# Projecting the first chunk's keys from unsplit f32 operands in a decoder layer on one core

## Chip, cores and metric

The kernel runs on one core of a Trainium2 chip. The metric is device time in microseconds, the median of the runs of one kernel; lower is better.

## What is computed

The reference is one decoder layer over `x` of shape (8, 128, 512): a self-attention over the batch axis at every position, a cross-attention of 32 query heads and 8 key/value heads on a context `ctx` of the same shape, and a mixture of three experts, each followed by a residual and a layer norm. Cut to what matters here:

```python
q = jnp.transpose(x, (2, 0, 1))                      # 512 positions, (8, 128) each
prob = jax.nn.softmax(jnp.einsum('lnc,lmc->lnm', q, q) / scale, axis=-1)
x = _layernorm(x + x + jnp.transpose(jnp.einsum('lnm,lmc->lnc', prob, q), (1, 2, 0)))
...
k = rmsnorm((ctx @ k_proj_w.T).reshape(B, KV, 8, 128).transpose(0, 2, 1, 3), k_norm_w)
v = (ctx @ v_proj_w.T).reshape(B, KV, 8, 128).transpose(0, 2, 1, 3)
attn = softmax(q @ k.T * scale + mask)
x = _layernorm(x + (attn @ v) @ o_proj_w.T)
x = _layernorm(x + experts(x))
```

## The kernel before, in words

The program is written out by hand: each of the five engines has one block of code, executed in the order in which it is written, and semaphores order the engines against each other. SP issues the DMAs.

Most matrix products are made at f32 accuracy from two parts of each operand: a high part in the type f32r (`hi`) and the rest (`lo` = raw − hi). A product is three matmuls, hi·hi, hi·lo and lo·hi, each 128 x 128 weights by 512 columns. A few products, as those of the self-attention, are made by one matmul on plain f32 operands; each of those stands in the trace as two records ("x8" for four).

The change is in the first stage, about the first 80 us, in which the self-attention and the keys are made side by side. The context comes in 8 chunks of 128 tokens. For chunk `i` and each half of the 1,024 key columns, `keys(i, half)` (L1458, through `project`, L1445) makes 4 x 3 matmuls into one PSUM bank. It needs the chunk in two parts and the key weights Wk in two parts:

- POOL splits the chunks: `split_ctx(i)` (L575) is two TENSOR_TENSOR instructions, hi (L571) and lo (L573).
- ACT copies the eight 256 KB pieces of Wk to the high part (`split_kv`, L745), DVE subtracts for the low part (`split_kv`, L995). The low part is written over the raw piece: `wk_lo` and `wk_raw` are the same memory.

From the keys, ACT sums the squares (`square_keys`, L765), DVE makes means (`key_means`, L1008), POOL takes the power −1/2 (`keys_rsqrt`, L564), DVE scales into `k_raw` (`norm_keys`, L1016), PE transposes (`turn_keys`, L1477) and ACT saves to `k_t` (`save_keys`, L774). The next but one `keys` may overwrite a bank once `norm_keys` has read it.

The self-attention runs in 8 steps between them. PE makes the scores of step `i` (`self_scores`, L1486), DVE masks and reduces them (`self_scores`, L1024 to L1030), ACT takes the exponential (`self_exp`, L757), DVE makes and transposes the probabilities (`self_probs`, L1035 to L1044), PE multiplies (`messages`, L1494) and DVE adds the result to `x1` (`add_messages`, L1053). `messages(i)` writes the bank that `add_messages(i - 1)` reads, so PE waits there for DVE.

Both kernels share PE's order after the head: `messages(0)`, `self_scores(2)`, `keys(1, 1)`, `messages(1)`, `turn_keys(0, 0)`, `turn_keys(0, 1)`, `keys(2, 0)`, `self_scores(3)` and so on; and DVE's: after `self_probs(1)` a few small instructions (L1065 to L1070, norm weights, gate and bias splits), `key_means(0)`, `add_messages(0)`, `self_scores(2)`, `norm_keys(0)`.

Of the kernel before, what the change touches and what calls it, by code (L numbers as in the profile page):

```python
# [24 lines left out]
P = 128  # L25
B = 8
D = 512
KT = D // P
# [150 lines left out]
def build(nc, x_nat, x_cols, x_rows, ctx_t, mask, wq_t, wkv_t, wo_t, qn_w, kn_w,  # L179
          gate_c, gate_last, gate_bias, w1, bias_nat, w2, out, q_dram, p_dram, bias_dram):  # L180
    with ExitStack() as stack:
# [58 lines left out]
        ctx_hl = sb("ctx_hl", [P, B, 2, 512], F32R)  # L240
        assert cur[0] == at_ab
        cur[0] = at["v_all"]
        ctx_raw = sb("ctx_raw", [P, B, 2, 512])
        wk_hi = sb("wk_hi", [P, KT, G * P], F32R)
        wk_lo = sb("wk_lo", [P, KT, G * P], F32R)
# [4 lines left out]
        wk_raw = sb("wk_raw", [P, KT, G * P])  # L250
# [69 lines left out]
        for w, where, order in ((0, "wq_hi_a", W1_ORDER), (1, "x_hi", W2_ORDER)):  # L320
            for k in range(KT):
# [45 lines left out]
        FF_FREE = {0: (24, 0), 1: (24, 0), 2: (32, 0), 3: (48, 0), 4: (48, 0), 5: (0, 58), 6: (0, 59), 7: (56, 0),  # L367
                   8: (0, 60), 9: (56, 56), 10: (0, 61), 11: (0, 64), 14: (60, 64), 17: (64, 64)}
        LAST = G * B - 1


        @block.sync
        def _(sp):
            def load_kv(n):
                raw_w = (wk_raw, wv_raw)[n // 8]
                sp.dma_start(raw_w[:, n % 4, bass.ts(n // 4 % 2, 512)], wkv_t[n]).then_inc(s.kv_dma[n], 16)

            def load_ctx(i):
                sp.dma_start(ctx_raw[:, i, 1, :], ctx_t[i]).then_inc(s.ctx_dma[i], 16)
# [5 lines left out]
            def load_rows(i):  # L385
                after(sp, s.a_msg, i - 1)
                sp.dma_start(rows[:, i % 2, :], x_rows[i]).then_inc(s.rows_dma[i % 2], 16)
# [6 lines left out]
            load_ctx(0)  # L394
            for n in range(4):
                load_kv(n)
            load_ctx(1)
            load_cols(1)
            load_rows(0)
            for n in range(4, 8):  # L400
                load_kv(n)
            one = lambda a: a.rearrange("(a d) -> a d", a=1)
            col = lambda a: a.rearrange("(d a) -> d a", a=1)
            for dst, src in (
# [139 lines left out]
        def _(pool):  # L544
# [21 lines left out]
            def split(hi, lo, raw, hi_done, lo_done, n):  # L566


                shape = list(raw.shape)
                unit = ones[:] if len(shape) == 2 else ones[:].unsqueeze(1)  # L570
                pool.tensor_tensor(hi, raw, unit.to_broadcast(shape), ALU.mult).then_inc(hi_done, 1)  # L571
                pool.wait_ge(hi_done, n + 1)
                pool.tensor_tensor(lo, raw, hi, ALU.subtract).then_inc(lo_done, 1)  # L573

            def split_ctx(i):  # L575

                pool.wait_ge(s.ctx_dma[i], 16)
                split(ctx_hl[:, i, 0, :], ctx_hl[:, i, 1, :], ctx_raw[:, i, 1, :], s.ctx_hi_done, s.ctx_lo_done, i)

            split_ctx(0)  # L580
            split_ctx(1)

            link(pool.memset(text_mean[:], 1.0 / ((P - VIS) * D)))
            keep(text_mean[:], ALU.is_ge, -VIS, [[0, P]], 1)
# [2 lines left out]
            link(pool.memset(row0[:], 1.0))  # L587
            pool.affine_select(out=row0[:], in_=row0[:], compare_op=ALU.is_ge, fill=0.0, base=0,
                               pattern=[[0, P]], channel_multiplier=-1).then_inc(s.consts, 1)

            def keys_rsqrt(i):
                pool.wait_ge(s.k_mean, i + 1)
                rsqrt(k_rstd[:], k_ms[:], G).then_inc(s.k_rsqrt, 1)

            for i in range(B - 1):
                if i + 2 < B:
                    split_ctx(i + 2)
                keys_rsqrt(i)


# [142 lines left out]
        def _(act):  # L743
# [3 lines left out]
            def split_kv(first, end):  # L747

                for n in range(first, end):
                    act.wait_ge(s.kv_dma[n], 16)  # L750
                    hi, raw_w = ((wk_hi, wk_raw), (wv_hi, wv_raw))[n // 8]
                    cols_ = bass.ts(n // 4 % 2, 512)
                    copy(hi[:, n % 4, cols_], raw_w[:, n % 4, cols_]).then_inc(s.kv_hi_done, 1)

            def self_exp(i):
                act.wait_ge(s.a_sub, i + 1)
                act.activation(sc_exp[:], sc_sub[:], ACT.Exp, scale=SELF_SCALE).then_inc(s.a_exp, 1)  # L757

            def square_keys(n, i, half):

                act.wait_ge(s.k_projected, n + 1)
                after(act, s.k_mean, i - 1)
                after(act, s.k_squared, n)
                for c in range(4):
                    ins = act.activation(junk[:, bass.ts(c, P)], pb[K_BANKS[i % 2][half]][:, bass.ts(c, P)], ACT.Square,  # L765
                                         accum_out=k_ss[:, i % 2, 4 * half + c:4 * half + c + 1])
                ins.then_inc(s.k_squared, 1)
# [21 lines left out]
            split_kv(4, 6)  # L789
            square_keys(0, 0, 0)  # L790
            split_kv(6, 8)
            self_exp(1)
            square_keys(1, 1, 0)
            square_keys(2, 0, 1)
            self_exp(2)
            square_keys(3, 1, 1)
            save_keys(0, 0)
# [193 lines left out]
        def _(dve):  # L991
# [5 lines left out]
            def split_kv(first, end):  # L997

                for n in range(first, end):
                    dve.wait_ge(s.kv_hi_done, n + 1)  # L1000
                    hi, lo, raw_w = ((wk_hi, wk_lo, wk_raw), (wv_hi, wv_lo, wv_raw))[n // 8]
                    cols_ = bass.ts(n // 4 % 2, 512)
                    rest(lo[:, n % 4, cols_], raw_w[:, n % 4, cols_], hi[:, n % 4, cols_]).then_inc(s.kv_lo_done, 1)

            def key_means(i):
                dve.wait_ge(s.k_squared, 3 if i == 0 else 2 * i + 2)
                after(dve, s.k_rsqrt, i)
                dve.tensor_scalar(k_ms[:], k_ss[:, i % 2, :], 1.0 / P, EPS, ALU.mult, ALU.add).then_inc(s.k_mean, 1)  # L1008

# [10 lines left out]
            def self_scores(i):  # L1020

                dve.wait_ge(s.a_scores, i + 1)
                after(dve, s.a_probs_t, i)
                link(dve.tensor_tensor(block_p[:], pb[0][:].rearrange("p (g n) -> p g n", g=CG),  # L1024
                                       blockmask[:].unsqueeze(1).to_broadcast([P, CG, P]), ALU.mult))
                dve.tensor_reduce(sc[:], block_p[:].rearrange("p g (l m) -> p g m l", m=B), AX,
                                  ALU.add).then_inc(s.a_extracted, 1)
                dve.wait_ge(s.a_extracted, i + 1)
                link(dve.tensor_reduce(sc_max[:], sc[:], AX, ALU.max))
                dve.tensor_tensor(sc_sub[:], sc[:], sc_max[:].unsqueeze(2).to_broadcast([P, CG, B]),  # L1030
                                  ALU.subtract).then_inc(s.a_sub, 1)

            def self_probs(i):
                dve.wait_ge(s.a_exp, i + 1)
                link(dve.tensor_reduce(sc_sum[:], sc_exp[:], AX, ALU.add))  # L1035
                link(dve.reciprocal(sc_rec[:], sc_sum[:]))
                link(dve.tensor_tensor(sc_p[:], sc_exp[:], sc_rec[:].unsqueeze(2).to_broadcast([P, CG, B]), ALU.mult))
                dve.tensor_tensor(block_p[:].rearrange("p g (l m) -> p g l m", m=B),
                                  sc_p[:].unsqueeze(2).to_broadcast([P, CG, GL, B]),
                                  blockmask[:].rearrange("p (l m) -> p l m", m=B).unsqueeze(1).to_broadcast([P, CG, GL, B]),  # L1040
                                  ALU.mult).then_inc(s.a_probs, 1)
                dve.wait_ge(s.a_probs, i + 1)
                after(dve, s.a_msg, i - 1)
                dve.transpose(out=block_pt[:, i % 2].rearrange("p g n -> p (g n)"),  # L1044
                              in_=block_p[:].rearrange("p g n -> p (g n)")).then_inc(s.a_probs_t, 1)
# [9 lines left out]

            dve.wait_ge(s.consts, 1)
            self_scores(0)
            split_kv(0, 4)
            self_probs(0)
            split_kv(4, 6)  # L1060
            self_scores(1)
            split_kv(6, 8)
            self_probs(1)
            dve.wait_ge(s.const_dma, 16 * N_CONST_DMA)
            dve.scalar_tensor_tensor(out=wqk[:], in0=qn_c[:], scalar=HEAD_SCALE, in1=kn_c[:],  # L1065
# [370 lines left out]
        def _(pe):  # L1436
# [10 lines left out]
            def project(hi, lo, i, half, bank_, first):  # L1447

                for k in range(KT):
                    if first:  # L1450
                        pe.wait_ge(s.kv_lo_done, first + k)
                    tok, out_c = bass.ts(k, P), bass.ts(half, 512)
                    pe.matmul(pb[bank_][:], ctx_hl[:, i, 0, tok], hi[:, k, out_c], start=(k == 0), stop=False)  # L1453
                    pe.matmul(pb[bank_][:], ctx_hl[:, i, 0, tok], lo[:, k, out_c], start=False, stop=False)  # L1454
                    ins = pe.matmul(pb[bank_][:], ctx_hl[:, i, 1, tok], hi[:, k, out_c], start=False, stop=(k == KT - 1))  # L1455
                return ins

            def keys(i, half):  # L1458

                pe.wait_ge(s.ctx_lo_done, i + 1)  # L1460
                after(pe, s.k_normed, i - 1)
                project(wk_hi, wk_lo, i, half, K_BANKS[i % 2][half], 1 + 4 * half if i == 0 else 0).then_inc(s.k_projected, 1)

            def values(i, half):

# [41 lines left out]

            pe.wait_ge(s.consts, 1)
            self_scores(0)
            keys(0, 0)  # L1510
            self_scores(1)
            keys(1, 0)
            keys(0, 1)
            messages(0)
            self_scores(2)
            keys(1, 1)
# [302 lines left out]
```

## Time and profile before

| what | value |
|---|---|
| runs of the kernel | 723.5 us median of 3 (722.93 to 725.38) |
| the profiled execution | 725.62 us |
| its span, first to last instruction | 723.9 us |
| mean granted TensorE clock | 0.994 |
| PE busy | 689.9 us (95%) |
| DVE busy | 510.3 us (70%) |
| ACT busy | 425.3 us (59%) |
| POOL busy | 356.7 us (49%) |

The profile is one execution, recorded per instruction. A timeline row gives the start in us from the first instruction, the duration, the engine, the line of the program, the operation with out<-in, the shapes and the count of instructions merged into the row; in brackets stand the idle time of the engine before it and who ended that wait. Durations of instructions that follow each other overlap a little, so the time that a step takes from the next one is read as the difference of two starts. The granted clock is a share of 2.4 GHz.

### The profile page before, as it was taken

How to read it: one execution, taken by the hardware profiler on the slowest of the kernel's cores; microseconds unless marked ns; L12 is line 12 of the kernel's file. 1: busy time of each engine (PE TensorE's matmuls, PEld its weight loads, DVE VectorE, ACT ScalarE, POOL GpSimd, SP SyncE). 2: the span in 40 equal slices, each digit the busy share in tenths (PEclk: the TensorE clock that was granted, in tenths of full speed). 3: DMA queues.
4: the chain of work that ended last, by engine and by line, in shares of the span. 5: the costliest groups of instructions: out<-in, count | busy, mean ns of one | idle time of the engine just before them, and what ended most of it. 6: DMA issues, size and time to landing. Idle time of an engine off the chain costs nothing.

```text
span 723.9 us, 12268 instructions
## 1 busy us (share of the span) xinstructions
PE 689.9 (95%) x3412; PEld 576.0 (80%) x3412; DVE 510.3 (70%) x1004; ACT 425.3 (59%) x1690; POOL 356.7 (49%) x350
## 2 busy tenths in 40 slices
PE   6999899989999999999999999999999888989995
PEld 5888778878888888888888888888888666778884
DVE  6888622558778878787778788777878876365454
ACT  4455323467766767777776776776776874323321
POOL 6443441466556546476466557457567994000000
PEclk9999999999999999999999999999999999999999
DMA  9643001346656656656566665665575420000001
GB/s 289 236 146 104 30 30 45 102 154 211 194 169 191 190 186 198 202 183 193 182 188 195 208 194 170 206 190 188 183 231 190 142 101 2 1 15 15 30 15 44
DMA packets 112987, 103.93 MB, mean 144 GB/s; under 512 B 13588, under 2 KB 79636, under 8 KB 112920
## 3 DMA queue, kind: packets, MB, share of 16 engines
q1 hardware_dynamic: 112920, 103.14, 44.9%
q8 instruction: 29, 0.48, 0.3%
q14 instruction: 38, 0.31, 0.1%
HBM read 68.47 MB, written 34.63 MB: 142 GB/s over the span
## 4 chain that ended last, share of the span: by engine, by line
PE 80%; DVE 10%; issue 4%; ACT 3%; POOL 2%; DMA 1%; POOLq 0%; SPq 0%; DVEq 0%; ACTq 0%
PE bank L1561 8%; PE bank L1563 8%; PE bank L1562 8%; PE bank L1576 7%; PE bank L1598 7%; PE bank L1599 7%; PE bank L1600 7%; PE bank L1443 5%; PE bank L1453 3%; PE bank L1455 3%; PE bank L1454 2%; PE bank L1725 2%; PE bank L1703 2%; PE bank L1702 2%; PE bank L1701 2%
## 5 line engine op out<-in xcount | busy, mean ns | idle before, releaser
L831 ACT ACTIVATE sx<-sx,neg_max 128x128 f32<-128x128 f32 x256 | 99.8, 391 | 76.3 <-DVE neg_max L1179 76.3
L564 POOL TENSOR_TENSOR q_rstd<-q_ms,neghalf 128x4 f32<-128x4 f32 x64 | 64.5, 1008 | 160.2 <-DVE q_ms L1137 156.8
L1598 PE MATMUL bank<-wo_hi,at_hi 128*128 128x512 f32 x256 | 105.3, 411 | 5.2 <-DVE at_lo L995 5.2
L1599 PE MATMUL bank<-wo_lo,at_hi 128*128 128x512 f32 x256 | 100.0, 390 | 0.0
L1600 PE MATMUL bank<-wo_hi,at_lo 128*128 128x512 f32 x256 | 99.9, 390 | 0.0
L839 ACT ACTIVATE sx<-sx,rsum 128x128 f32<-128x128 f32 x256 | 81.3, 390 | 5.4 <-DVE rsum L1183 5.4
L824 ACT ACTIVATE junk<-bank 128x128 f32<-128x128 f32 x256 | 66.5, 273 | 17.8 <-PE bank L1563 17.5
L1576 PEld LDWEIGHTS bank<-k_t,q_t 128*128 128x128 f32 x512 | 66.7, 191 | 6.6 <-issue 1.8
L1146 DVE TENSOR_TENSOR q_n<-bank,q_rstd 128x512 f32<-128x512 f32 x64 | 44.3, 692 | 39.0 <-POOL q_rstd L564 39.0
L1561 PE MATMUL bank<-wq_hi_a,x_hi 128*128 128x512 f32 x176 | 68.8, 391 | 1.5 <-DVE x_lo L995 1.5
L564 POOL TENSOR_TENSOR rstd<-ve,neghalf 128x1 f32<-128x1 f32 (+1 forms) x18 | 11.2, 621 | 119.7 <-DVE ve L1114 114.1
L995 DVE TENSOR_TENSOR pt_lo<-pt,pt_hi 128x512 fp32r<-128x512 f32 x60 | 52.1, 868 | 25.1 <-ACT pt_hi L745 24.7
L1576 PE MATMUL bank<-k_t,q_t 128*128 128x128 f32 x512 | 67.5, 274 | 1.4 <-DVE sx L1174 1.4
L1563 PE MATMUL bank<-wq_hi_a,x_lo 128*128 128x512 f32 x176 | 68.5, 389 | 0.0
L1562 PE MATMUL bank<-wq_lo_a,x_hi 128*128 128x512 f32 x176 | 68.5, 389 | 0.0
L1598 PEld LDWEIGHTS bank<-wo_hi,at_hi 128*128 128x128 f32 x256 | 48.3, 189 | 14.0 <-DVE at_lo L995 6.0
L1189 DVE STREAM_TRANSPOSE p_b<-sx 128x512 f32<-128x512 f32 x60 | 42.7, 712 | 22.5 <-ACT sx L839 22.5
L1600 PEld LDWEIGHTS bank<-wo_hi,at_lo 128*128 128x128 f32 x256 | 48.1, 188 | 10.2
L1599 PEld LDWEIGHTS bank<-wo_lo,at_hi 128*128 128x128 f32 x256 | 48.3, 189 | 7.9
L745 ACT ACTIVATE pt_hi<-pt 128x512 fp32r<-128x512 f32 x60 | 37.5, 626 | 28.2 <-DMA pt<-p_dram 28.0
L824 ACT ACTIVATION_READ_ACCUMULATOR junk<-bank 128x1 f32 x256 | 52.4, 205 | 0.0
L1174 DVE TENSOR_TENSOR sx<-bank,mask_sb 128x512 f32<-128x512 f32 x64 | 43.7, 682 | 8.3 <-PE bank L1576 8.3
(206 smaller groups left out, 1791.9 us busy)
## 6 DMA issues: line engine op xcount, KB each, us to landing
q_dram<-q_b SPq DMA_DIRECT2D x64, 256.0 KB, 2.1
q_t<-q_dram SPq DMA_DIRECT2D x256, 64.0 KB, 2.1
p_dram<-p_b SPq DMA_DIRECT2D x60, 256.0 KB, 2.1
pt<-p_dram SPq DMA_DIRECT2D x240, 64.0 KB, 2.0
raw<-wq_t SPq DMA_DIRECT2D x32, 256.0 KB, 3.0
raw<-wo_t SPq DMA_DIRECT2D x32, 256.0 KB, 3.0
w_raw<-w SPq DMA_DIRECT2D x24, 256.0 KB, 3.1
cols<-x_cols SPq DMA_DIRECT2D x8, 256.0 KB, 3.0
```

What stands on the lines that cost most here:

```text
L564: return pool.tensor_tensor(dst, src, neghalf[:, 0:n], ALU.pow)
L824: ins = act.activation(junk[:, bass.ts(h, P)], pb[Q_BANKS[t % 2]][:, bass.ts(h, P)], ACT.Square, accum_out=q_ss[:, t % 2, h:h + 1])
L831: ins = act.activation(sx[:, h, :], sx[:, h, :], ACT.Exp, bias=neg_max[:, h:h + 1], accum_out=esum[:, h:h + 1])
L839: ins = act.activation(sx[:, h, :], sx[:, h, :], ACT.Copy, scale=rsum[:, h:h + 1])
L995: return dve.tensor_tensor(lo, raw, hi, ALU.subtract)
L1561: pe.matmul(bank_, x_hi[:, b, k, :], hi, start=(k == 0), stop=False)
L1562: pe.matmul(bank_, x_hi[:, b, k, :], lo, start=False, stop=False)
L1563: ins = pe.matmul(bank_, x_lo[:, b, k, :], hi, start=False, stop=(k == KT - 1))
L1576: ins = pe.matmul(pb[0][:, bass.ts(i, P)], q_t[:, t % 2, i, :], k_t[:, g, bass.ts(b, P)], start=True, stop=True)
L1598: pe.matmul(pb[4][:], at_hi[:, h, :], hi, start=(h == 0), stop=False)
L1599: pe.matmul(pb[4][:], at_hi[:, h, :], lo, start=False, stop=False)
L1600: ins = pe.matmul(pb[4][:], at_lo[:, h, :], hi, start=False, stop=(h == R - 1))
```

## The change

The keys of chunk 0 are no longer made by `keys(0, half)` but by a new `first_keys(half)`: four matmuls on the unsplit f32 chunk and the raw pieces of Wk, each waiting for its piece's DMA alone. What follows from it in the order of the other work:

- The low parts of Wk overwrite the raw pieces, so DVE's `split_kv` now waits for `first_keys` of the same half, and stands behind `self_probs(0)` (pieces 0 to 3) and behind `self_scores(1)` (pieces 4 to 7).
- POOL splits chunk 1 first, behind its small constants, then 2, 3, 0, 4 to 7; chunk 0 is still split for the values.
- SP loads chunk 1 and the first `rows` behind all of Wk.
- PE's order at the head is `self_scores(0)`, `first_keys(0)`, `self_scores(1)`, `first_keys(1)`, `keys(1, 0)`; ACT squares the second half of chunk 0 ahead of `self_exp(1)`.

```diff
+        CTX_ORDER = (1, 2, 3, 0, 4, 5, 6, 7)
...
             for n in range(4):
                 load_kv(n)
-            load_ctx(1)
             load_cols(1)
-            load_rows(0)
             for n in range(4, 8):
                 load_kv(n)
+            load_ctx(1)
+            load_rows(0)
...
             def split_ctx(i):
                 pool.wait_ge(s.ctx_dma[i], 16)
-                split(ctx_hl[:, i, 0, :], ctx_hl[:, i, 1, :], ctx_raw[:, i, 1, :], s.ctx_hi_done, s.ctx_lo_done, i)
-
-            split_ctx(0)
-            split_ctx(1)
+                if i == 0:
+                    pool.wait_ge(s.k_projected, 2)
+                split(ctx_hl[:, i, 0, :], ctx_hl[:, i, 1, :], ctx_raw[:, i, 1, :], s.ctx_hi_done, s.ctx_lo_done,
+                      CTX_ORDER.index(i))
...
+            split_ctx(1)
...
             for i in range(B - 1):
-                if i + 2 < B:
-                    split_ctx(i + 2)
+                split_ctx(CTX_ORDER[i + 1])
                 keys_rsqrt(i)
...
             split_kv(6, 8)
+            square_keys(1, 0, 1)
             self_exp(1)
-            square_keys(1, 1, 0)
-            square_keys(2, 0, 1)
+            square_keys(2, 1, 0)
             self_exp(2)
...
                     dve.wait_ge(s.kv_hi_done, n + 1)
+                    if n < 8:
+                        dve.wait_ge(s.k_projected, 1 + n // 4)
...
-                dve.wait_ge(s.k_squared, 3 if i == 0 else 2 * i + 2)
+                dve.wait_ge(s.k_squared, 2 * i + 2)
...
             self_scores(0)
+            self_probs(0)
             split_kv(0, 4)
-            self_probs(0)
-            split_kv(4, 6)
             self_scores(1)
-            split_kv(6, 8)
+            split_kv(4, 8)
             self_probs(1)
...
-                pe.wait_ge(s.ctx_lo_done, i + 1)
+                pe.wait_ge(s.ctx_lo_done, CTX_ORDER.index(i) + 1)
                 after(pe, s.k_normed, i - 1)
-                project(wk_hi, wk_lo, i, half, K_BANKS[i % 2][half], 1 + 4 * half if i == 0 else 0).then_inc(s.k_projected, 1)
+                project(wk_hi, wk_lo, i, half, K_BANKS[i % 2][half], 1 + 4 * half if i == 1 else 0).then_inc(s.k_projected, 1)
+
+            def first_keys(half):
+                pe.wait_ge(s.ctx_dma[0], 16)
+                for k in range(KT):
+                    pe.wait_ge(s.kv_dma[4 * half + k], 16)
+                    ins = pe.matmul(pb[K_BANKS[0][half]][:], ctx_raw[:, 0, 1, bass.ts(k, P)], wk_raw[:, k, bass.ts(half, 512)],
+                                    start=(k == 0), stop=(k == KT - 1))
+                ins.then_inc(s.k_projected, 1)
...
             self_scores(0)
-            keys(0, 0)
+            first_keys(0)
             self_scores(1)
+            first_keys(1)
             keys(1, 0)
-            keys(0, 1)
             messages(0)
```

DVE, from its first instruction to the end of `self_probs(0)` and the low parts behind it, as it stood:

```order
L1024 TENSOR_TENSOR block_p<-bank,blockmask 128x512
L1026 TENSOR_REDUCE sc<-block_p 128x32
L1029 TENSOR_REDUCE sc_max<-sc 128x4
L1030 TENSOR_TENSOR sc_sub<-sc,sc_max 128x32
L995 TENSOR_TENSOR wk_lo<-wk_raw,wk_hi 128x512 x4
L1035 TENSOR_REDUCE sc_sum<-sc_exp 128x4
L1036 RECIPROCAL sc_rec<-sc_sum 128x4
L1037 TENSOR_TENSOR sc_p<-sc_exp,sc_rec 128x32
L1038 TENSOR_TENSOR block_p<-sc_p,blockmask 128x512
L1044 STREAM_TRANSPOSE block_pt<-block_p 128x512
L995 TENSOR_TENSOR wk_lo<-wk_raw,wk_hi 128x512 x2
```

and as it stands now, to the second group of low parts:

```order
L1033 TENSOR_TENSOR sc_sub<-sc,sc_max 128x32
L1038 TENSOR_REDUCE sc_sum<-sc_exp 128x4
L1039 RECIPROCAL sc_rec<-sc_sum 128x4
L1040 TENSOR_TENSOR sc_p<-sc_exp,sc_rec 128x32
L1041 TENSOR_TENSOR block_p<-sc_p,blockmask 128x512
L1047 STREAM_TRANSPOSE block_pt<-block_p 128x512
L996 TENSOR_TENSOR wk_lo<-wk_raw,wk_hi 128x512 x4
L1027 TENSOR_TENSOR block_p<-bank,blockmask 128x512
L1029 TENSOR_REDUCE sc<-block_p 128x32
L1032 TENSOR_REDUCE sc_max<-sc 128x4
L1033 TENSOR_TENSOR sc_sub<-sc,sc_max 128x32
L996 TENSOR_TENSOR wk_lo<-wk_raw,wk_hi 128x512 x4
```

The same instructions stand there; the probabilities of step 0 have moved ahead of the first four low parts, and the last four low parts stand together behind the scores of step 1.

POOL, behind the memset of `neghalf`, with the splits of chunks 0 and 1 as they stood:

```order
L560 MEMSET neghalf 128x16
L571 TENSOR_TENSOR ctx_hl<-ctx_raw,ones 128x512
L573 TENSOR_TENSOR ctx_hl<-ctx_raw,ctx_hl 128x512
L571 TENSOR_TENSOR ctx_hl<-ctx_raw,ones 128x512
L573 TENSOR_TENSOR ctx_hl<-ctx_raw,ctx_hl 128x512
L583 MEMSET text_mean 128x128
```

and now, with the splits of chunks 1 and 2 behind the constants and one `keys_rsqrt` behind them:

```order
L561 MEMSET neghalf 128x16
L584 MEMSET text_mean 128x128
L550 AFFINE_SELECT text_mean<-text_mean 128x128
L586 MEMSET vis_mean 128x128
L550 AFFINE_SELECT vis_mean<-vis_mean 128x128
L588 MEMSET row_54 128x128
L589 AFFINE_SELECT row_54<-row_54 128x128
L572 TENSOR_TENSOR ctx_hl<-ctx_raw,ones 128x512
L574 TENSOR_TENSOR ctx_hl<-ctx_raw,ctx_hl 128x512
L572 TENSOR_TENSOR ctx_hl<-ctx_raw,ones 128x512
L574 TENSOR_TENSOR ctx_hl<-ctx_raw,ctx_hl 128x512
L565 TENSOR_TENSOR k_rstd<-k_ms,neghalf 128x8
```

The constants moved ahead of all splits, and the split of chunk 0 moved behind those of chunks 2 and 3 (not in these rows).

PE, its first instructions now:

```order
L1497 MATMUL bank<-cols 128x128 x4
L1471 MATMUL bank<-wk_raw,ctx_raw 128x512 x4
L1497 MATMUL bank<-cols 128x128 x4
L1471 MATMUL bank<-wk_raw,ctx_raw 128x512 x4
L1455 MATMUL bank<-wk_hi,ctx_hl 128x512
L1456 MATMUL bank<-wk_lo,ctx_hl 128x512
L1457 MATMUL bank<-wk_hi,ctx_hl 128x512
```

Two groups of four f32 matmuls stand where there were two groups of twelve on split parts, one behind each of the first two score steps.

## Rows read from the trace of the kernel before

**Rows 1.** The page, the chain that ended last, shares by engine.

```profile
PE 80%; DVE 10%; issue 4%; ACT 3%; POOL 2%; DMA 1%; POOLq 0%; SPq 0%; DVEq 0%; ACTq 0%
```

**Rows 2.** Timeline of PE: start, duration, instruction, [idle before <-who ended it].

```profile
3.73 2.05 PE L1486 MATMUL bank<-cols 128*128 128x128 f32 x8 [3.73 <-DMA cols<-x_cols]
8.88 0.77 PE L1453 MATMUL bank<-wk_hi,ctx_hl 128*128 128x512 f32 x1 [3.10 <-DVE wk_lo L995]
...
25.37 1.05 PE L1494 MATMUL bank<-block_pt,rows 128*128 128x128 f32 x8
...
28.00 0.63 PE L1477 MATMUL bank<-ident,k_raw 128*128 128x128 f32 x4 [0.87 <-ACT k_t L774]
...
596.35 0.50 PE L1598 MATMUL bank<-wo_hi,at_hi 128*128 128x512 f32 x1 [2.03 <-DVE at_lo L995]
...
646.40 0.76 PE L1725 MATMUL bank<-w_hi,ht_hi 128*128 x1 [2.07 <-DVE ht_lo L995]
```

**Rows 3.** The chain in order of time: start, duration, what.

```profile
12.21 0.43 PE bank L1454
...
15.79 0.23 PE bank L1454
...
31.36 0.89 PE bank L1486 x8
```

**Rows 4.** Timeline of DVE.

```profile
8.05 4.43 DVE L995 TENSOR_TENSOR wk_lo<-wk_raw,wk_hi 128x512 fp32r<-128x512 f32 x4
12.40 0.17 DVE L1035 TENSOR_REDUCE sc_sum<-sc_exp 128x4 f32<-128x32 f32 x1
...
14.47 1.25 DVE L995 TENSOR_TENSOR wk_lo<-wk_raw,wk_hi 128x512 fp32r<-128x512 f32 x2
15.64 0.68 DVE L1024 TENSOR_TENSOR block_p<-bank,blockmask 128x512 f32<-128x512 f32 x1
...
19.17 0.17 DVE L1035 TENSOR_REDUCE sc_sum<-sc_exp 128x4 f32<-128x32 f32 x1
...
21.18 0.12 DVE L1065 SCALAR_TENSOR_TENSOR wqk<-qn_c,kn_c 128x1 f32<-128x1 f32 x1
...
22.23 0.17 DVE L1008 TENSOR_SCALAR k_ms<-k_ss 128x8 f32<-128x8 f32 x1 [0.34 <-ACT junk L765]
...
22.91 0.68 DVE L1024 TENSOR_TENSOR block_p<-bank,blockmask 128x512 f32<-128x512 f32 x1
...
25.14 1.28 DVE L1016 TENSOR_TENSOR k_raw<-bank,k_rstd 128x512 f32<-128x512 f32 x2
...
32.29 0.69 DVE L1024 TENSOR_TENSOR block_p<-bank,blockmask 128x512 f32<-128x512 f32 x1 [0.77 <-PE bank L1486]
...
39.66 1.29 DVE L1016 TENSOR_TENSOR k_raw<-bank,k_rstd 128x512 f32<-128x512 f32 x2 [1.16 <-POOL k_rstd L564]
```

**Rows 5.** Timeline of ACT.

```profile
5.76 1.38 ACT L745 ACTIVATE wk_hi<-wk_raw 128x512 fp32r<-128x512 f32 x2 [3.68 <-DMA wk_raw<-wkv_t]
...
8.44 0.21 ACT L757 ACTIVATE sc_exp<-sc_sub 128x32 f32<-128x32 f32 x1
```

**Rows 6.** Timeline of POOL, splits of chunks 1 and 2.

```profile
8.80 1.44 POOL L571 TENSOR_TENSOR ctx_hl<-ctx_raw,ones 128x512 fp32r<-128x512 f32 x1 [2.07 <-DMA ctx_raw<-ctx_t]
10.31 1.62 POOL L573 TENSOR_TENSOR ctx_hl<-ctx_raw,ctx_hl 128x512 fp32r<-128x512 f32 x1
...
15.52 1.10 POOL L571 TENSOR_TENSOR ctx_hl<-ctx_raw,ones 128x512 fp32r<-128x512 f32 x1 [1.57 <-DMA ctx_raw<-ctx_t]
```

**Rows 7.** Timeline of DVE, the last of the first four low parts alone.

```profile
10.71 1.77 DVE L995 TENSOR_TENSOR wk_lo<-wk_raw,wk_hi 128x512 fp32r<-128x512 f32 x1
```

**Rows 8.** Timeline of SP's queue: issue of the twelfth load and the one after it.

```profile
6.05 1.15 SPq L376 DMA_DIRECT2D wk_raw<-wkv_t  x2
```

**Rows 9.** DMA issues, the twelfth load alone: KB, us from issue to landing.

```profile
wk_raw<-wkv_t SPq DMA_DIRECT2D x1, 256.0 KB, 5.9
```

**Rows 10.** Busy time by stretch: PE, PEld, DVE, ACT, POOL, granted clock, DMA share, GB/s.

```profile
646.35:649.75 3.40, 3.35 (x8) 2.70 (x9) 2.18 (x6) 0.00 (x0) 0.54 (x1) 0.50 0.22 82
```

## The prediction

> **What bounds the kernel now.** I read the page first. PE holds 80% of the chain that ended last [rows 1], so an idle PE or a slow one is what costs time. Then PE's timeline at the head [rows 2]: the scores of step 0 end at 3.73 + 2.05 = 5.78, and the first key matmul starts at 8.88 after 3.10 us of idling for DVE's first low part. The chain in order of time [rows 3] shows a second loss there: a 512-column matmul takes 0.43 us at 12.21 and 0.23 us at 15.79. These are PE's two clock levels, 1.2 and 2.4 GHz; the first 15 us are at the lower one, although the page's clock line does not show it. So the change aims at a real gap: 3.1 us of idle PE and a late rise of the clock.
>
> Then I read DVE's timeline in the same stretch, and it decides [rows 4]. From 8.05 to the key means at 22.23 DVE stands still for 0.34 us in all: it has nearly as much to do as PE. Its scaling of the first keys runs from 25.14 to 26.42, and PE's messages of step 1 end at 25.37 + 1.05 = 26.42 too [rows 2]: the two engines reach `turn_keys(0, 0)`, which needs both, together. Behind that come `turn_keys(0, 1)` (0.87 us of waiting for ACT [rows 2]), `keys(2, 0)` and `self_scores(3)`, for which DVE waits 0.77 us at 32.29 [rows 4]. From there on a loop of DVE and POOL paces the stage (at 39.66 DVE waits 1.16 us for POOL's power) and PE waits for it a little. So a gain on PE at the head counts only if DVE's `norm_keys(0)` ends earlier. A loss on DVE counts in full.
>
> **The change, DVE first.** No DVE instruction goes or comes; the order and the waits change. I walk it with the starts of before.
>
> - Scores of step 0: unchanged, DVE is free at 8.05. Next stand now the probabilities, which need ACT's exponential, done at 8.44 + 0.21 = 8.65 [rows 5]. Before, the first low parts filled that time. DVE starts at 8.69, a loss of 0.64, and takes 14.47 − 12.40 = 2.07 [rows 4]: 10.76.
> - Low parts 0 to 3 now wait for `first_keys(0)`, which may start at 5.8: the first piece of Wk is there at 5.76 [rows 5]. No row shows an f32 matmul of 512 columns. The nearest is a score step, four f32 matmuls of 128 columns: 0.89 us at the high clock [rows 3], 2.05 with its tail at the low one [rows 2]. I take 0.89 and twice that, 1.78; the bounds are 0.23 (an f32r matmul) and 2.05. Before, the clock rose after about 6 us of work without a pause, from 8.88 to 14.9 (between the two rows of [rows 3]). Now PE works without a pause from 3.73, so I put the rise at 9.7. By then 2.2 of the four are done, the other 1.8 take 1.6: 11.3. DVE waits 0.6. With the clock high all along they end at 9.4 (no wait), with it low throughout at 12.9 to 14.0 (2.1 to 3.2 of wait).
> - The four low parts took 12.40 − 8.05 = 4.35, while two take 15.64 − 14.47 = 1.17 elsewhere [rows 4]. The extra 2.0 is POOL's: its two instructions for chunk 1 ran from 8.80 to 11.93 [rows 6], and the low part beside the second took 1.77 [rows 7]. Now chunk 1 is the twelfth load, and that slot lands at 6.05 + 5.9 = 11.95 [rows 8, 9]. POOL splits it from 12.0 to about 15.1, on top of low parts that start at 11.35. The collision has moved with the work, and I take 4.35 again: 15.7. Bounds: 2.34 (no collision) and 4.35 plus the stretch by chunk 2's split, another 2.0.
> - Scores of step 1, 25.14 − 22.91 = 2.23: 17.9. POOL's split of chunk 2 (from 15.52 [rows 6]) falls on them, as before, and stretches little. Low parts 4 to 7, 2 x 1.17: 20.3; `first_keys(1)` is done by 15.8, so no wait. Probabilities of step 1, 21.18 − 19.17 = 2.01: 22.3. Small instructions, 22.23 − 0.34 − 21.18 = 0.71: 23.0. Here the 0.34 of waiting for ACT goes, since chunk 0's squares are long done. Means and `add_messages(0)`, 22.91 − 22.23 = 0.68: 23.7. Scores of step 2, 2.23: 25.9. `norm_keys(0)`, 1.28: **27.2, against 26.4 before: +0.8 us**. In terms: +0.64 (exponential), +0.6 (first keys), −0.34 (squares), −0.1 from the score step.
>
> The collision bears on one rule. The rows show low parts of 1.77 us beside POOL and 0.6 from start to start elsewhere. The Trainium skill, on the page "SBUF — State Buffer" (Who interferes with whom), says that a VectorE instruction with two SBUF inputs and a GpSimd instruction that reads SBUF exclude each other, that whichever issued first holds the port to its end, and advises to put the loss where it is off the critical path. The trace agrees in kind: the change puts it on DVE, the engine that is late. By that rule an unlucky order would cost DVE the whole of both POOL instructions, 1.10 us [rows 6] and a little more, some 2.3 in all against the 2.0 of the rows; the sum would be 0.3 us worse.
>
> **PE.** It works from 5.8: first keys to 11.3, scores of step 1 to 12.2, second first keys (4 x 0.89) to 15.75, `keys(1, 0)` (12 x 0.23) to 18.5, messages and scores to 20.3, `keys(1, 1)` to 23.1. That is 2.3 us ahead of before, where messages of step 1 began at 25.37 [rows 2]. But these wait for `add_messages(0)` at 23.7, take 1.05, end at 24.8, and PE then idles until `turn_keys(0, 0)` at 27.25: **2.45 us**, in a place where it had hardly any before. The lead is waited away.
>
> **That gap has its own price, the clock.** At 646.40 PE started after 2.07 us of idling [rows 2], and from 646.35 for 3.4 us the granted clock was 0.50, the 1.2 GHz level [rows 10]. After 2.03 us at 596.35 [rows 2] it did not fall at once. The new gap is longer than both, and the 0.87 us behind the first `turn_keys` follows it. So I expect the lower level while `keys(2, 0)` and `self_scores(3)` run, and DVE waits for these already. In 3.4 us eight matmuls run at 0.43 that would take 1.84 at 0.23: 1.6 us lost. At the start PE needed 6 us of work to come out of the lower level: 14 matmuls, 2.8 lost. Since the transposes and the 0.87 leave PE half idle at first, I take the middle, 2.2.
>
> ACT and SP cost nothing: ACT waits for these engines anyway, and what SP delays (chunk 1, the first rows) is the twelfth and thirteenth load, counted above. POOL's later splits lie behind its powers, as before.
>
> **Sum:** +0.8 + 2.2 = **+3.0 us**, on the profiled execution 725.62 + 3.0 = 728.6 with a span of 726.9. Its own time lies 2.1 above the median of the runs, so I give the forecast on the median: 723.5 + 3.0 = **726.5**. A measurement of this kernel tells about 0.3% (2.2 us) from no change.
>
> **Rivals.**
> 1. *The clock holds.* DVE is late, but the gap does not lower the clock. For it: 2.03 us at 596.35 did not. Against: the gap is longer and followed by another. +0.8 alone: 724.3; with the bounds of the walk 723.5 to 726.
> 2. *Faster: DVE's low parts escape POOL.* Place: low parts 0 to 3. It decides whether at most one of them still stands when chunk 1 lands, by an early rise of the clock and a load later than 11.95. Price: 4.35 falls to 2.34, the 0.6 of waiting goes too: 0.8 − 2.0 − 0.6 = −1.8, 721.7; PE's gap is then under 1 us, and the clock holds. Against it: the probabilities end at 10.76 at the earliest, 1.2 us before the load, and four low parts need 2.3.
> 3. *Both prices at their upper ends.* The clock stays low through `first_keys(0)` (DVE waits 1.5 more) and again for 6 us: 0.8 + 1.5 + 2.8 = +5.1, 728.6; with a second collision, 730.6.
>
> **Chances.** The forecast 0.50 (its own range, from +0.8 + 1.2 to +1.6 + 2.8: 725.5 to 727.9), the clock holds 0.28, faster 0.11, both prices high 0.11. The range takes in most of the first two and half of the last: 723.0 to 729.0. Slower by over 0.3% means above 725.7: nearly all of the forecast, rival 3 and a little of rival 1, 0.58. Faster by over 0.3% means under 721.3, the better half of rival 2: 0.06. The rest, 0.36, is within.
>
> **What would show it.** In the profile of the changed kernel: first key matmuls from 5.8 on, about 1.8 us each and then 0.9; the first low part after 11 and one or two of the first four at over 1.4 us; `norm_keys(0)` ending near 27.2; PE idle for over 2 us before the first transposes; a stretch of granted clock 0.50 between 26 and 35. I am wrong if `norm_keys(0)` ends before 26, or if the clock stays at 1.00 through that gap.

## The result, and the profile after

| | before | after |
|---|---|---|
| median of the runs, us | 725.11 (721.83 to 728.31, 22 runs) | 727.83 (723.69 to 732.33, 22 runs) |
| profiled execution, us | 725.62 | 727.58 |
| its span, us | 723.9 | 725.8 |

The ratio is 1.0035, with a 95% interval of 1.0018 to 1.0051: the change makes the kernel slower by 1.3 to 3.7 us. The forecast said 726.5 and slower by over 0.3% as the likeliest case.

PE's timeline of the changed kernel shows the head of the program. Columns are start, duration, instruction, and in brackets the idle time before it and who ended it; it answers to [rows 2].

```profile
3.56 2.05 PE L1497 MATMUL bank<-cols 128*128 128x128 f32 x8 [3.56 <-DMA cols<-x_cols]
5.73 4.44 PE L1471 MATMUL bank<-wk_raw,ctx_raw 128*128 128x512 f32 x8
...
10.89 3.60 PE L1471 MATMUL bank<-wk_raw,ctx_raw 128*128 128x512 f32 x8
...
23.52 1.13 PE L1505 MATMUL bank<-block_pt,rows 128*128 128x128 f32 x8
...
26.83 0.66 PE L1488 MATMUL bank<-ident,k_raw 128*128 128x128 f32 x4 [2.19 <-DVE k_raw L1019]
...
28.36 1.09 PE L1488 MATMUL bank<-ident,k_raw 128*128 128x128 f32 x4 [0.87 <-ACT k_t L775]
```

The 3.10 us of waiting at 8.88 are gone: PE works from 3.56 on, with two short waits of 0.67 us at 15.16 and 0.47 us at 19.54, and messages of step 1 begin at 23.52 instead of 25.37. But the transposes of the first keys begin at 26.83, after 2.19 us of standing still; before there was no such gap. Most of the idle time was not removed, it moved 18 us down.

The stretches by time (PE, PEld, DVE, ACT, POOL, granted clock, DMA share, GB/s) show what came with the gap; they answer to [rows 10]:

```profile
27.75:31.15 3.40, 2.79 (x9) 2.44 (x10) 2.19 (x5) 1.15 (x2) 2.23 (x2) 0.50 0.58 209
35.00:107.00 72.00, 68.99 (x371) 57.88 (x370) 47.79 (x105) 31.06 (x123) 30.57 (x34) 1.00 0.28 78
```

The granted clock is 0.50, the 1.2 GHz level, for 3.4 us behind the gap. Before, there was no such stretch between 15 and 600 us.

DVE's timeline answers to [rows 4]:

```profile
8.66 0.18 DVE L1038 TENSOR_REDUCE sc_sum<-sc_exp 128x4 f32<-128x32 f32 x1 [0.68 <-ACT sc_exp L758]
...
10.68 3.30 DVE L996 TENSOR_TENSOR wk_lo<-wk_raw,wk_hi 128x512 fp32r<-128x512 f32 x4
13.90 0.68 DVE L1027 TENSOR_TENSOR block_p<-bank,blockmask 128x512 f32<-128x512 f32 x1
...
16.47 3.58 DVE L996 TENSOR_TENSOR wk_lo<-wk_raw,wk_hi 128x512 fp32r<-128x512 f32 x4
...
25.50 1.28 DVE L1019 TENSOR_TENSOR k_raw<-bank,k_rstd 128x512 f32<-128x512 f32 x2
...
33.99 0.69 DVE L1027 TENSOR_TENSOR block_p<-bank,blockmask 128x512 f32<-128x512 f32 x1 [2.10 <-PE bank L1497]
...
41.37 1.29 DVE L1019 TENSOR_TENSOR k_raw<-bank,k_rstd 128x512 f32<-128x512 f32 x2 [1.16 <-POOL k_rstd L565]
```

`norm_keys(0)` ends at 25.50 + 1.28 = 26.78 against 26.42: DVE is 0.36 us late. The scores of step 3, for which DVE waits on PE, start at 33.99 against 32.29: 1.70 late. So 0.36 of the loss is DVE's order, and 1.70 − 0.36 = 1.34 is lost by PE between 26.8 and 34, where the clock is down. From there the lateness stays: 1.71 at `norm_keys(2)` (41.37 against 39.66), and 725.8 − 723.9 = 1.9 at the end of the span.

POOL's timeline answers to [rows 6]:

```profile
11.85 1.58 POOL L572 TENSOR_TENSOR ctx_hl<-ctx_raw,ones 128x512 fp32r<-128x512 f32 x1 [7.17 <-DMA ctx_raw<-ctx_t]
13.51 1.60 POOL L574 TENSOR_TENSOR ctx_hl<-ctx_raw,ctx_hl 128x512 fp32r<-128x512 f32 x1
15.46 1.04 POOL L572 TENSOR_TENSOR ctx_hl<-ctx_raw,ones 128x512 fp32r<-128x512 f32 x1 [0.35 <-DMA ctx_raw<-ctx_t]
16.58 1.72 POOL L574 TENSOR_TENSOR ctx_hl<-ctx_raw,ctx_hl 128x512 fp32r<-128x512 f32 x1
```

Chunk 1 is split from 11.85, where the working put it at 12.0, on top of the first low parts; the split of chunk 2 falls on the second group.

### The profile page after: what moved, and what is told of

Its sections match the earlier page's. It is cut to its first block, busy times and chain, and to the rows that moved or that the text cites. A ratio compares the mean times of both kernels' runs of the same rounds, so it can differ in the third digit from the quotient of the medians.

```text
span 725.8 us, 12262 instructions
## 1 busy us (share of the span) xinstructions
PE 691.8 (95%) x3404; PEld 573.6 (79%) x3404; DVE 511.8 (71%) x1004; ACT 423.9 (58%) x1690; POOL 357.0 (49%) x350
## 4 chain that ended last, share of the span: by engine, by line
PE 78%; DVE 11%; issue 4%; ACT 3%; POOL 2%; DMA 1%; SPq 0%; POOLq 0%; DVEq 0%; ACTq 0%
PE bank L1572 8%; PE bank L1573 8%; PE bank L1574 8%; PE bank L1587 7%; PE bank L1609 7%; PE bank L1610 7%; PE bank L1611 7%; PE bank L1445 5%; PE bank L1455 2%; PE bank L1456 2%; PE bank L1457 2%; PE bank L1736 2%; PE bank L1714 2%; PE bank L1713 2%; PE bank L1738 2%
## 5 line engine op out<-in xcount | busy, mean ns | idle before, releaser
L996 DVE TENSOR_TENSOR pt_lo<-pt,pt_hi 128x512 fp32r<-128x512 f32 x60 | 54.3, 904 | 26.9 <-ACT pt_hi L746 26.6
```

The costliest lines, as they stand in the source:

```text
L996: return dve.tensor_tensor(lo, raw, hi, ALU.subtract)
```

## Experiments

Theory A, that of the forecast: the new order makes DVE late for `turn_keys(0, 0)`, PE stands there about 2 us, and the gap takes the clock. Theory B: the clock fell in that profile by chance. Theory C: only DVE's lateness costs. Theory D: whatever is won or lost at the head is given back later. Fillers below are matmuls whose results nothing reads.

### The changed kernel again

> The changed kernel once more, for a second profile. Theory A (DVE arrives late at norm_keys(0), PE idles about 2.2 us before turn_keys(0, 0), and that gap itself lowers the clock): again a gap of 1.9 to 2.6 us, again a stretch of granted clock 0.50 between 25 and 35 us, DVE's scores of step 3 at 33.5 to 36. Theory B (the fall of the clock in the first profile was chance): the gap is there, the clock stays at 1.00, scores of step 3 at 32.4 to 32.9. Time: 2 to 3 us over the kernel before by A, under 1 us by B.

Measured: 728.88 us, ratio 1.0056 (1.0036 to 1.0075). PE's timeline, the stretch behind the gap, and DVE's `norm_keys(0)` and scores of step 3:

```profile
26.90 0.66 PE L1488 MATMUL bank<-ident,k_raw 128*128 128x128 f32 x4 [1.91 <-DVE k_raw L1019]
```

```profile
28.83:32.23 3.40, 3.40 (x11) 2.72 (x9) 1.95 (x5) 0.69 (x1) 3.17 (x3) 0.50 0.51 184
```

```profile
25.57 1.28 DVE L1019 TENSOR_TENSOR k_raw<-bank,k_rstd 128x512 f32<-128x512 f32 x2
...
34.33 0.69 DVE L1027 TENSOR_TENSOR block_p<-bank,blockmask 128x512 f32<-128x512 f32 x1 [2.38 <-PE bank L1497]
```

The gap and the fall came again. Each run also lists its mean granted clock: the mean over runs is 0.9910 for the changed kernel (22 runs) and 0.9938 for the kernel before (29 runs); the six further runs of the changed kernel, made beside those 29, have 0.9892. One stretch of 3.4 us at half clock takes 0.5 x 3.4 / 724 = 0.0023 off that mean, so a run of the changed kernel holds one or two such stretches more, by this estimate. B falls.

### Work in the gap

```diff
             messages(1)
+            for _ in range(8):
+                pe.matmul(pb[1][:], ctx_hl[:, 1, 0, bass.ts(0, P)], wk_hi[:, 0, bass.ts(0, 512)], start=True, stop=True)
             turn_keys(0, 0)
```

> The changed kernel with eight more matmuls (128x512, f32r) on PE in the gap between messages(1) and turn_keys(0, 0), into a bank that nothing reads; they fill about 1.8 us of the 2.2. Theory A: the clock stays at 1.00 through 23 to 35 us, keys(2, 0) runs at 0.23 us a matmul, DVE's scores of step 3 start at 32.4 to 32.9, where they started at 33.99; the time is 1.3 to 2.2 us under the changed kernel, 0.3 to 1 us over the kernel before. Theory C (the loss is DVE's lateness and its waits alone, PE's clock does not matter because DVE paces the stage): the time stays that of the changed kernel within 0.5 us.

Measured: 725.34 us, ratio 1.0006 (0.9989 to 1.0022). PE, the clock, and DVE:

```profile
24.12 2.08 PE L1530 MATMUL bank<-wk_hi,ctx_hl 128*128 128x512 f32 x8
26.55 0.66 PE L1488 MATMUL bank<-ident,k_raw 128*128 128x128 f32 x4 [0.34 <-DVE k_raw L1019]
```

```profile
23.00:35.00 12.00, 10.79 (x62) 8.84 (x61) 9.71 (x21) 5.12 (x23) 7.47 (x6) 1.00 0.58 193
```

```profile
10.65 2.50 DVE L996 TENSOR_TENSOR wk_lo<-wk_raw,wk_hi 128x512 fp32r<-128x512 f32 x4
...
15.36 4.41 DVE L996 TENSOR_TENSOR wk_lo<-wk_raw,wk_hi 128x512 fp32r<-128x512 f32 x4
...
32.36 0.69 DVE L1027 TENSOR_TENSOR block_p<-bank,blockmask 128x512 f32<-128x512 f32 x1 [0.77 <-PE bank L1497]
```

Eight matmuls that do nothing make the kernel faster, 725.34 us against 728.88 of the changed kernel beside it: the clock stays at 1.00 in the head, and DVE gets step 3's scores at 32.36 (32.29 before the change). That is 1.63 us earlier than in the changed kernel's first profile. 0.29 of it is DVE's, whose `norm_keys(0)` happened to start at 25.21 and not at 25.50; the other 1.34 is PE's. The clock is the larger part of the loss, and C falls. Without the fall in the head, the change neither costs nor gains anything that can be measured. The clock did not hold everywhere, though: in this profile it fell for 3.4 us at 158 us, near PE's first multiply with Wo, and the mean over the 12 runs is 0.9928. The stretch around that multiply:

```profile
150.00:165.00 15.00, 12.76 (x56) 10.41 (x55) 10.19 (x18) 9.25 (x42) 10.84 (x10) 0.89 0.50 153
```

### Half the work in the gap

The same loop with `range(4)`.

> The changed kernel with half the filler: four matmuls into the unused bank between messages(1) and turn_keys(0,0), whose results nothing reads. The gap in front of turn_keys(0,0) shrinks from about 2.0 us to about 1.2. Theory A with a fall that follows any gap of this size: 0.50 for 3.4 us between 26 and 33 us, VectorE's first ss3 near 34, time 2 to 3 us over the kernel before (1.003 to 1.004). Theory A with a fall that needs the whole gap: 1.00 there, ss3 near 32.4, time within 1 us of before, as with eight fillers.

Measured: 726.45 us, ratio 1.0024 (1.0006 to 1.0043). PE and the stretch behind:

```profile
27.54 0.65 PE L1488 MATMUL bank<-ident,k_raw 128*128 128x128 f32 x4 [1.26 <-DVE k_raw L1019]
29.06 0.63 PE L1488 MATMUL bank<-ident,k_raw 128*128 128x128 f32 x4 [0.87 <-ACT k_t L775]
```

```profile
29.89:33.29 3.40, 3.40 (x10) 2.61 (x9) 1.52 (x3) 0.52 (x1) 3.32 (x3) 0.50 0.19 70
```

A gap of 1.26 us with the 0.87 behind it was followed by the same fall as the whole gap. With eight fillers 0.34 and 0.87 were not. Each is one profile; the mean clocks of the runs, 0.9924 with four fillers and 0.9928 with eight, hardly differ and the intervals overlap, so how often four fillers are too few is not shown. The first piece of Wk came 0.70 us late in this profile, which moved everything here down.

### DVE's order turned to the new one

`key_means(0)` and `norm_keys(0)` move ahead of the gate and bias work, `turn_keys(0, 0)` ahead of `messages(1)`. Beyond the lines shown, DVE's steps up to `self_scores(3)` move ahead of that work too, and ACT saves the keys of chunk 0 ahead of the exponential of step 2:

```diff
+            key_means(0)
             self_probs(1)
+            norm_keys(0)
...
-            messages(1)
             turn_keys(0, 0)
+            messages(1)
             turn_keys(0, 1)
```

> The changed kernel with DVE's and PE's order adapted to the early keys: key_means(0) ahead of self_probs(1) and norm_keys(0) behind it, the small norm, gate and bias instructions later, key_means(1) ahead of self_probs(2), turn_keys(0, 0) ahead of messages(1) on PE, and ACT saves the keys of chunk 0 ahead of the exponential of step 2. Theory A: norm_keys(0) ends at about 23.3 in place of 26.8, PE has no gap over 1 us between 20 and 30, the clock stays at 1.00, DVE's scores of step 3 start at 29.5 to 30.5 (33.99 in the changed kernel, 32.29 before); the time is 3 to 4.5 us under the changed kernel and 1.5 to 2.5 under the kernel before. Theory D (the stage is paced by the DVE and POOL loop from 30 us on and gives the lead back): scores of step 3 start early, but those of step 7 stand where they stood before, and the time is that of the kernel before.

Measured: 725.32 us, ratio 0.9987 (0.9973 to 1.0001). The profile missed what was expected. DVE and PE:

```profile
12.42 5.25 DVE L996 TENSOR_TENSOR wk_lo<-wk_raw,wk_hi 128x512 fp32r<-128x512 f32 x4 [1.14 <-PE bank L1474]
...
24.29 1.25 DVE L1019 TENSOR_TENSOR k_raw<-bank,k_rstd 128x512 f32<-128x512 f32 x2
```

```profile
6.57 5.75 PE L1474 MATMUL bank<-wk_raw,ctx_raw 128*128 128x512 f32 x8 [0.96 <-DMA wk_raw<-wkv_t]
...
25.60 0.66 PE L1491 MATMUL bank<-ident,k_raw 128*128 128x128 f32 x4 [1.59 <-DVE k_raw L1019]
```

Here Wk's first piece was 0.96 us late and the first keys took 5.75, so DVE waited 1.14 for them and its low parts then stood fully under both splits of POOL. A gap of 1.59 was left, and the clock fell behind it. The order alone does not remove the gap in every run. The profiled run is the slowest of the twelve (722.11 to 727.00), and their mean clock, 0.9946, is not under that of the kernel before, so the profile may not stand for the others.

### The splits kept away from the low parts

```diff
+            load_ctx(1)
             load_cols(1)
...
-            load_ctx(1)
             load_rows(0)
...
-                split_ctx(CTX_ORDER[i + 1])
                 keys_rsqrt(i)
+                if i < 2:
+                    split_ctx(i + 2)
...
```

> The changed kernel with chunk 1 loaded where it was before (behind the first four pieces of Wk) and with POOL's split of chunk 2 behind the first power, so that no split of POOL runs beside a low part of Wk on DVE. Theory A with the collision as the term that makes DVE late: the eight low parts take 0.6 us each from start to start (4.8 in all, where they took 6.7), norm_keys(0) starts at 23.3 to 23.9 in place of 25.50, PE's gap falls under 1 us, the clock stays at 1.00; the time is 2.5 to 3.7 us under the changed kernel and 0.5 to 1.7 under the kernel before. If the low parts stay stretched, POOL is not what stretches them, and the time stays.

Measured: 725.14 us, ratio 0.9988 (0.9969 to 1.0007). DVE, PE, and the clock:

```profile
11.17 2.82 DVE L1001 TENSOR_TENSOR wk_lo<-wk_raw,wk_hi 128x512 fp32r<-128x512 f32 x4
...
16.18 2.49 DVE L1001 TENSOR_TENSOR wk_lo<-wk_raw,wk_hi 128x512 fp32r<-128x512 f32 x4
...
24.12 1.27 DVE L1024 TENSOR_TENSOR k_raw<-bank,k_rstd 128x512 f32<-128x512 f32 x2
```

```profile
20.26 1.16 PE L1502 MATMUL bank<-cols 128*128 128x128 f32 x8 [1.97 <-DMA cols<-x_cols]
```

```profile
21.65:25.05 3.40, 3.40 (x9) 2.67 (x9) 3.30 (x7) 0.23 (x1) 3.32 (x3) 0.50 1.07 403
```

The collision is worth a little less than it was said to be: `norm_keys(0)` starts at 24.12 instead of 25.50, where 23.3 to 23.9 was expected (the last 0.46 us of POOL's split of chunk 1 still lie beside the first low part). But PE now waits 1.97 us for the third x column block, and the clock falls behind that wait. The gap only changed its place. There the fall costs little: PE comes to `turn_keys(0, 0)` without a wait, and DVE gets step 3's scores when it got them before the change (32.29). In the next run, without the wait for the block, PE stands there again, so here it had that time to spare.

```profile
26.48 0.60 PE L1493 MATMUL bank<-ident,k_raw 128*128 128x128 f32 x4
```

```profile
32.24 0.69 DVE L1032 TENSOR_TENSOR block_p<-bank,blockmask 128x512 f32<-128x512 f32 x1 [1.74 <-PE bank L1502]
```

### The same, with that block loaded earlier

The edit above, and `load_cols(2)` ahead of `load_x(0)` on SP.

> The changed kernel with the loads and the GpSimd order alone: the context split kept away from the low parts, and the third x column block ahead of the first half of x_nat, VectorE's and TensorE's order left as the change has it. Theory A: the low parts take about 2.5 to 2.8 us per four, no wait for the column block at 20 us, norm_keys(0) ends at 24.5 to 25.4, so TensorE, which is about 1.5 us earlier than in the run with the late column block, stands before turn_keys(0,0) for 1.5 to 2.3 us, the clock falls there to 0.50, and the time is between 1 us under and 1.5 us over the kernel before. If the collision on GpSimd alone was what cost the time, no gap over 1 us is left and the time is 1.5 to 2.5 us under before.

Measured: 725.55 us, ratio 1.0009 (0.9993 to 1.0026). PE and the stretch behind:

```profile
25.27 0.66 PE L1493 MATMUL bank<-ident,k_raw 128*128 128x128 f32 x4 [2.19 <-DVE k_raw L1024]
```

```profile
27.57:30.97 3.40, 3.40 (x10) 2.63 (x9) 1.59 (x3) 0.58 (x1) 3.32 (x3) 0.50 0.55 211
```

As theory A had it: PE is earlier too, so it stands 2.19 us before `turn_keys(0, 0)` again and the clock goes. Making DVE faster and PE faster together leaves the gap as it was, only earlier: step 3's scores start at 32.70, against 33.99 in the changed kernel and 32.29 before.

### All three adaptations, twice

DVE's order, POOL's order and the two loads together.

> The change with three adaptations together: key_means(0), norm_keys(0) and the wqk multiply ahead of the mean and bias work on VectorE (turn_keys(0,0) then ahead of messages(1) on TensorE), no split of a context chunk on GpSimd while the low parts of Wk are made, and the third x column block loaded before the first half of x_nat. Theory A (VectorE's lateness makes a gap, the gap takes the clock): norm_keys(0) ends at 20.7 to 21.9 us, TensorE waits nowhere over 1 us between 16 and 30 us, the granted clock stays at 1.00 there, the first ss3 of VectorE starts at 28.8 to 30 (32.29 before the change), and the time is 2.5 to 3.5 us under the kernel before, a ratio of 0.995 to 0.9965. Theory D (a lead in the prologue is given back in the loop): ss3 as early, but the time within 1 us of the kernel before. If the clock falls for another reason than a gap, ss3 starts no earlier than 30.5 and the time is 1 to 1.5 us under before at best.

Measured: 723.46 us, ratio 0.9983 (0.9968 to 0.9997). The first transposes, the next wait, and the clock:

```profile
21.70 0.66 PE L1496 MATMUL bank<-ident,k_raw 128*128 128x128 f32 x4
23.33 1.13 PE L1513 MATMUL bank<-block_pt,rows 128*128 128x128 f32 x8 [0.98 <-DVE x L1061]
```

```profile
16.00:31.00 15.00, 13.45 (x81) 11.39 (x80) 14.25 (x29) 6.24 (x30) 9.27 (x8) 1.00 0.98 344
```

The head does all that was expected: no gap over 1 us, the clock at 1.00, step 3's scores at 29.56, and `norm_keys(2)` 2.1 us ahead of before (37.56 against 39.66). But the time fell by less than the 2.5 to 3.5 us expected. In this profile the lead was lost at 156 us, at PE's first multiply with Wo. PE's row there before the change and with the adaptations, POOL's rows ahead of these in the same order, and the clock with the adaptations:

```profile
156.50 0.50 PE L1598 MATMUL bank<-wo_hi,at_hi 128*128 128x512 f32 x1 [2.03 <-DVE at_lo L995]
```

```profile
156.60 0.79 PE L1617 MATMUL bank<-wo_hi,at_hi 128*128 128x512 f32 x1 [4.17 <-DVE at_lo L1001]
```

```profile
150.96 1.04 POOL L571 TENSOR_TENSOR wo_hi<-raw,ones 128x512 fp32r<-128x512 f32 x1 [5.13 <-DMA raw<-wo_t]
```

```profile
151.09 1.04 POOL L572 TENSOR_TENSOR wo_hi<-raw,ones 128x512 fp32r<-128x512 f32 x1 [7.30 <-DMA raw<-wo_t]
```

```profile
154.42:161.24 6.82, 4.64 (x11) 3.67 (x12) 5.75 (x9) 3.00 (x14) 5.36 (x6) 0.50 0.51 163
```

POOL stood 7.30 us for a piece of Wo, and the power that DVE and then PE need was queued behind that split. The load was issued 2.0 us earlier than before (145.9 against 147.9) but took 5.1 us to land instead of 3.0; why is not shown. PE waited the lead away, and the clock went with it for 6.8 us. So D holds in part, in this profile. The second time:

> The three adaptations again, unchanged, beside the two others on one chip: the ratio to the kernel before again at 0.997 to 0.9995 if the first measurement was right, and below the unchanged changed kernel's 1.0035 by 4 to 5 thousandths.

Measured: 723.83 us, ratio 0.9987 (0.9969 to 1.0006). Here that load took 2.6 us, the wait at Wo was 1.69 us, the clock held there, and the span 722.2 against 723.9 of before. Both ratios lie below the changed kernel's 1.0035, by 5 thousandths.

### The power ahead of the Wo split, with and without the rest

```diff
-                queries_rsqrt(i + 3)
+                if i != 2:
+                    queries_rsqrt(i + 3)
...
                     split_wo(2 * j)
+                    if j:
+                        queries_rsqrt(i + 4)
                     split_wo(2 * j + 1)
```

> The three adaptations together, and in the attention GpSimd takes the power for query tile 5 ahead of the split of the fourth Wo piece instead of behind it, so that it no longer stands behind that piece's load. If the lead of 2 us is lost at 156 us because that power waits for the load: TensorE's first multiply with Wo starts at 152.5 to 154.5 (156.60 in the run with the three adaptations, 156.50 before the change), its wait there is under 1.5 us, the clock holds, nothing takes it back in the loop up to 596, and the time is 4 to 5.5 us under the kernel before, a ratio of 0.9925 to 0.9945. If the lead is lost to something else there (the split itself, the DMA queue), the multiply starts after 155.5 and the time stays within 1 us of the run with the three adaptations.

> The kernel before with that one move on GpSimd alone. It has the wait (2.03 us before the first multiply with Wo), so the move alone should start it at 154 to 155 and be worth 1.5 to 2.3 us, a ratio of 0.997 to 0.998. What the run with all edits gains beyond this is what the context keys' head is worth when nothing later takes it back: about 2 us. If this run alone gains 4 us or more, the head is worth nothing.

Measured: 722.33 us, ratio 0.9973 (0.9955 to 0.9991) with all edits, and 723.03 us, ratio 0.9981 (0.9966 to 0.9997) on the kernel before. PE with all edits:

```profile
152.99 0.50 PE L1620 MATMUL bank<-wo_hi,at_hi 128*128 128x512 f32 x1
```

The multiply starts at 152.99 with no wait, as expected, but the total gain, 2.0 us by the ratio, is less than half of the 4 to 5.5 us. The next multiply with Wo then waits 1.34 us at 161.76. The move alone brings 1.4 us; what the head adds to it, 0.0008, lies inside the intervals. So a head that is 2 us earlier in the profile is worth 0.6 to 1.2 us by the three ratios (0.0008, 0.0013 and 0.0017 of 725), and where the rest goes stays open: one profile each shows a place, not a mean. The version with all edits has the lowest median of all, and its interval lies under both kernels.

## Why the prediction was right

**Its mechanism held.** PE's 3.1 us were not on the path, DVE's order decided, PE's lead was waited away before `turn_keys(0, 0)` (2.19 and 1.91 us, 2.45 forecast), and the gap took the clock. Filling the gap removed the loss. Rival 1, that the clock holds, did not happen in either profile of the changed kernel; the filled kernel, in which it held in the head, stands at 1.0006, and the interval takes in both no loss and the 0.8 us that the rival was priced at. Rival 2 did not happen: POOL's split did fall on the low parts. Rival 3's late first keys came in the two profiles in which Wk's first piece was late (1.14 us of waiting on DVE in one, 0.30 in the other).

**DVE's term was too large: +0.8 forecast, +0.36 and +0.43 measured** (`norm_keys(0)` ends at 26.78 and 26.85).
- The wait for the exponential was right: 0.68 against 0.64.
- The wait of 0.6 for `first_keys(0)` did not come: the first low part starts at 10.68, not 11.35. The f32 matmul costs what was taken, 3.60 / 4 = 0.90 at 2.4 GHz, but the clock rose before 9.7: with 4.44 for the first four, about one of them ran at 1.2 GHz (1.8 + 3 x 0.9 = 4.5), not 2.2. The Trainium skill, on the page "TensorE: Matmul & The Clock Gate" (Part 1: The HAM clock gate), says that the count of slow matmuls at the start changes from run to run of one kernel; the profiles here agree, with 4.13 to 5.75 us for these four, and 4.44 and 5.08 in the two of the changed kernel.
- The collision was right in sum and wrong in place. From start to start the two groups took 3.22 and 3.50 us, together 6.72, where 4.35 + 2.34 = 6.69 was forecast; in other profiles it was 4.41 and 2.48, or 2.50 and 4.41, by duration. With the splits moved away, but for those 0.46 us, they took 2.82 and 2.49; from start to start that is 2.74 + 2.40 = 5.14, so the splits cost about 1.6 us here, not 2.0.
- The scores of step 1 took 16.47 − 13.90 = 2.57 where 2.23 was taken: POOL's split of chunk 2, which was to stretch them little, cost them 0.34. That takes back about half of what the missing 0.6 saved.

**The clock's term was too large: +2.2 forecast, +1.34 measured**, and 1.61 in the second profile (2.04 late at step 3, 0.43 of it DVE's). The level lasted 3.4 us, as in [rows 10]. The step that failed is the middle taken between 1.6 and 2.8: it should have been the lower end or a little less. (The forecast's own range began lower still, at 1.2, for which its working names no row.) In the second profile the fall began behind the transposes, lay whole on the matmuls and cost 1.61. In the first it began at 27.75, ahead of the second transposes, and the 0.87 us of waiting for ACT lay partly inside it, where a slow clock loses nothing.

**The sum** was +3.0; the first profile gave +1.9 and the medians +2.7 (1.3 to 3.7). That it came so near to the medians is in part luck: both terms were too large, and as measured they add up to 1.70 and 2.04. Where the runs lose the rest is not shown. The absolute forecast of 726.5 is 1.3 under the median because it stood on three runs of before at 723.5, where 22 runs gave 725.11.

## What to carry to other kernels

Before idle time is removed from an engine, look at what the engine meets next: if another engine is just as late there, the idle time moves down, and a short scattered wait becomes one long one that can cost the clock as well. A gain at the head counts only when every engine that reaches the meeting point becomes earlier, and each wait that is removed has to be followed to the place where the next one appears. Whether a clock fall is part of a loss can be tried with matmuls that nothing reads, enough of them to fill the gap.

## What the runs showed that was not expected

**The fall can follow shorter gaps than forecast.** In the head of six profiles the clock fell to 0.50 for 3.4 us behind a gap of 1.26 (with 0.87 behind it) to 2.19 us. But length alone does not decide: the second profile of the changed kernel also stood for 1.61 us at 20.18 and the clock held, and so it did through 1.39 to 1.42 us at 39 us in the three profiles with all adaptations.

**The same gap does not always do it.** Before the expert layer's first products PE stands 2.03 to 2.08 us in every profile. In [rows 10] the clock fell there; in the kernel with the earlier column block it did not:

```profile
646.10 0.47 PE L1741 MATMUL bank<-w_hi,ht_hi 128*128 x1 [2.04 <-DVE ht_lo L1001]
```

```profile
646.00:650.00 4.00, 3.90 (x20) 3.36 (x21) 2.22 (x6) 0.24 (x1) 0.54 (x1) 1.00 0.19 70
```

It fell there in eight of twelve profiles. The first multiply with Wo is a second such place. The clock fell around it in five profiles, with waits of 1.90 to 4.17 us (eight fillers, DVE's order, the splits, the loads, and the first of all three adaptations), and held in five others with 1.69 to 2.03 us, the two kernels' among them. So a difference of 1 us between two single profiles of this kernel says little: one fall more or less, hundreds of microseconds from the edit, is worth as much.
